# Starting the attention stage: loads ahead of its setup, the values' table on another engine, first tables through four banks

**Profiler page.** One profiled execution on the slowest core, in us unless ns is written; L12 is line 12 of the kernel. 1 busy time (PEld: TensorE's weight loads), 2 busy tenths in 40 slices (PEclk: granted clock), 3 DMA queues, 4 the chain that ended last, 5 costly groups with the idle time before them and its releaser, 6 DMA issues. The chain is left out here.

```text
span 6839.8 us, 161890 instructions
## 1 busy us (share of the span) xinstructions
PE 6234.7 (91%) x66892; PEld 3426.6 (50%) x66892; DVE 4326.1 (63%) x9393; ACT 3341.3 (49%) x5811; POOL 1240.5 (18%) x1295
## 2 busy tenths in 40 slices
PE   5777799999999999999999999999999999858887
PEld 2433355555555555555555555555555555436554
DVE  4555466666666666666666666666666666468885
ACT  2333255555555555555555555555555555512222
POOL 2333011111111111111111111111111111123333
PEclk8898699999999999999999999999999999979998
DMA  3444212222222222122222122222222221034443
GB/s 96 150 140 145 37 34 34 37 40 35 34 37 34 35 33 34 34 41 37 36 33 35 34 34 33 34 33 39 38 36 37 34 34 30 16 102 144 134 127 101
DMA packets 285132, 377.63 MB, mean 55 GB/s; under 512 B 135199, under 2 KB 220417, under 8 KB 271621
## 3 DMA queue, kind: packets, MB, share of 16 engines
q1 hardware_dynamic: 272132, 342.40, 23.1%
q0 software_dynamic: 12288, 25.21, 1.5%
HBM read 244.04 MB, written 129.62 MB: 55 GB/s over the span
## 5 line engine op out<-in xcount | busy, mean ns | idle before, releaser
L1085 DVE TENSOR_REDUCE tmax<-pp 128x1 f32<-128x512 f32 x4096 | 2773.4, 686 | 827.8 <-PE pp L876 770.9
L1050 ACT ACTIVATE prob<-pp 128x512 f32<-128x512 f32 x4096 | 2378.5, 597 | 1272.2 <-DVE pp L1121 815.9
L876 PE MATMUL pp<-kpk,qpk 96*128 96x512 bf16 (+7 forms) x5632 | 1607.1, 330 | 51.9 <-DVE tmax L1085 25.2
L886 PE MATMUL pp<-qpk,kpk 98*128 98x512 bf16 (+7 forms) x5632 | 1609.4, 331 | 40.7 <-PEq L960 19.6
L1121 DVE TENSOR_TENSOR pp<-pp,dt 128x160 f32<-128x160 f32 (+2 forms) x2560 | 800.8, 313 | 877.5 <-PE pp L886 869.2
L1161 POOL COPY dt<-prob 128x768 f32<-128x768 f32 (+2 forms) x640 | 434.0, 678 | 4463.1 <-PE pp L898 4463.1
L898 PE MATMUL pp<-prob,vs 128*17 128x512 f32 (+3 forms) x11264 | 1090.2, 487 | 0.6 <-issue 0.3
L886 PEld LDWEIGHTS pp<-qpk,kpk 98*128 98x128 bf16 (+1 forms) x5632 | 492.3, 100 | 814.8 <-ACT prob L1050 560.4
L847 PE MATMUL pp<-qpk,rkp 96*128 96x64 bf16 (+1 forms) x6144 | 776.6, 282 | 55.3 <-PEq L835 39.8
L876 PE MATMUL pp<-identb,dt 128*32 128x32 bf16 (+1 forms) x5632 | 805.2, 203 | 0.0
L876 PEld LDWEIGHTS pp<-kpk,qpk 96*128 96x128 bf16 (+1 forms) x5632 | 528.7, 100 | 549.5 <-DVE tmax L1085 372.9
(11 more groups left out here) (143 smaller groups left out, 4717.3 us busy)
## 6 DMA issues: line engine op xcount, KB each, us to landing
qpk<-q_parts SPq DMA_DIRECT2D x384, 128.0 KB
kpk<-k_parts SPq DMA_DIRECT2D x384, 128.0 KB, 7.1
xin<-in_L_attn_x_dram SPq DMA_DIRECT2D x32, 1024.0 KB, 5.7
rb<-recip_by_head SPq DMA_DIRECT2D x256, 128.0 KB, 2.7
q_parts<-part SPq DMA_DIRECT2D x96, 256.0 KB, 2.2
k_parts<-part SPq DMA_DIRECT2D x96, 256.0 KB, 2.3
v_by_block<-vout SPq DMA_DIRECT2D x128, 128.0 KB, 1.7
rb<-v_by_block SPq DMA_DIRECT2D x64, 256.0 KB, 7.2
```

The source lines that it names most:

```text
L876: mm = pe.matmul(o, l, r, start=(n == 0), stop=(n == len(mms) - 1), skip_group_check=True)
L886: mm = pe.matmul(out[:, lo - c * CH:hi - c * CH], kpk[0:rows, b3, at:at + P], qpk[0:rows, b4, h * S + lo:h * S + hi], start=(n == 0), stop ...
L1050: act.activation(prob[:, q % RING * HB + t % HB], bank(ST_BANKS[t % 3]), ACT.Exp, scale=SCALE).then_inc(exp_ok, 1)
L1085: v.tensor_reduce(tmax[:, t // NC, t % NC:t % NC + 1], bank(S_BANKS[t % 2]), AX, ALU.max).then_inc(s_free, 1)
```

**Timings so far.**

- median of three runs: 6846.11 us (6841.18 to 6854.78)
- profiled execution: 6841.53 us
- its span: 6839.8 us
- TensorE busy: 6234.7 us, 91%
- VectorE busy: 4326.1 us, 63%
- ScalarE busy: 3341.3 us, 49%
- GpSimd busy: 1240.5 us, 18%
- mean granted clock of TensorE: 0.954

**Computes.**

```python
rel_idx = jnp.clip(pos[None, :] - pos[:, None], -MAX_REL, MAX_REL) + MAX_REL
rel_k = rel_k_emb[rel_idx]
rel_v = rel_v_emb[rel_idx]
scores = jnp.einsum('bihd,bjhd->bhij', Q, K) * inv_sqrt_dk
scores = scores + jnp.einsum('bihd,ijd->bhij', Q, rel_k) * inv_sqrt_dk
attn = jax.nn.softmax(scores, axis=-1)
ctx = jnp.einsum('bhij,bjhd->bihd', attn, V)
ctx = ctx + jnp.einsum('bhij,ijd->bihd', attn, rel_v)
```

**Modification.** The loads of q for groups 0 and 1 and of k for group 0 are issued in the setup, behind the three loads of constants and ahead of the wait for the split keys' table. The subtraction that finishes `rvt` moves from VectorE, in the setup, to GpSimd, in the attention, behind the values of the first two groups; TensorE waits for it behind the first scores. The first 24 tables go through banks 4, 5, 6 and 7 in turn; the later ones still through bank 7 alone.

```diff
+def load_q(sp, dr, w, g, b4):
+
+    for n, part in enumerate(Q_PARTS):
+        sp.dma_start(w["qpk"][n * DK:(n + 1) * DK, b4], dr["q"][part, bass.ds(g * DK, DK)]).then_inc(w["q_in"][b4], 16)
+    sp.dma_start(w["qpk"][ROWS:C_ROWS, b4], dr["c"][:, bass.ds(g * HB, HB)].rearrange("r h t -> r (h t)")).then_inc(w["q_in"][b4], 16)
+
+
+def load_k(sp, dr, w, g, b3):
+
+    for n, part in enumerate(K_PARTS):
+        sp.dma_start(w["kpk"][n * DK:(n + 1) * DK, b3], dr["k"][part, bass.ds(g * DK, DK)]).then_inc(w["k_in"][b3], 16)
...
+            for g in range(UNIT):
+                load_q(sp, dr, w, g, g)
+            load_k(sp, dr, w, 0, 0)
             sp.wait_ge(split, 1)
...
-            for r, (lo, hi) in enumerate(((0, XA), (XA, XW))):
-                done(v.tensor_tensor(w["rvt"][:, lo:hi], w["rvt"][:, lo:hi],
-                                     rvb[:, r].unsqueeze(1).broadcast_to([P, hi - lo, DK]), ALU.subtract))
+            v.wait_ge(split, 1)
...
+        EARLY_BANKS = (4, 5, 6, 7)
...
         @blk.sync
         def _(sp):
-            for g in range(UNIT):
-                load_q(sp, g, g)
-            load_k(sp, 0, 0)
             for g in range(UNIT, Q_BUFS):
-                load_q(sp, g, g)
+                load_q(sp, dr, w, g, g)
             for g in range(1, K_BUFS):
-                load_k(sp, g, g)
+                load_k(sp, dr, w, g, g)
             sp.sem_inc(vraw_free, 1)
...
-            def table(f, b4):
+            def table(f, b4, banks=(SPARE,)):
 
 
                 q = qpk[0:ROWS, b4:b4 + UNIT].rearrange("r s (h j a) -> r a (s h) j", h=HB, a=P)
@@ -833,9 +834,9 @@
                     for b in range(b4, b4 + UNIT):
                         pe.wait_ge(q_in[b], 16 * (len(Q_PARTS) + 1))
                         pe.sem_inc(q_in[b], -16 * (len(Q_PARTS) + 1))
-                else:
-                    pe.wait_ge(dt_ok, f)
-                out = bank(SPARE).rearrange("p (x h j) -> p x h j", h=UNIT * HB, j=NB)
+                if f >= len(banks):
+                    pe.wait_ge(dt_ok, f - len(banks) + 1)
+                out = bank(banks[f % len(banks)]).rearrange("p (x h j) -> p x h j", h=UNIT * HB, j=NB)
...
-                table(f, 0)
+                table(f, 0, EARLY_BANKS)
             pe.wait_ge(dt_ok, DF)
             pe.sem_inc(dt_ok, -DF)
...
             pe.wait_ge(ones_ok, 2)
+            pe.wait_ge(rvt_ok, 2)
...
-                src = bank(SPARE).rearrange("p (x h j) -> p h j x", h=UNIT * HB, j=NB)
+                src = bank(banks[f % len(banks)]).rearrange("p (x h j) -> p h j x", h=UNIT * HB, j=NB)
...
-                table_out(f, 0)
+                table_out(f, 0, EARLY_BANKS)
...
+            for r, (lo, hi) in enumerate(((0, XA), (XA, XW))):
+                pool.tensor_tensor(w["rvt"][:, lo:hi], w["rvt"][:, lo:hi],
+                                   w["rvb"][:, r].unsqueeze(1).broadcast_to([P, hi - lo, DK]), ALU.subtract
+                                   ).then_inc(rvt_ok, 1)
```

More of the change, by code:

```diff
@@ L713, in attend @@
         S_BANKS, ST_BANKS, RELV_BANK, SPARE = (2, 3), (6, 4, 5), 4, 7
-        q_in, k_in = [sem(f"q_in{i}") for i in range(Q_BUFS)], [sem(f"k_in{i}") for i in range(K_BUFS)]
+        EARLY_BANKS = (4, 5, 6, 7)
+        q_in, k_in = w["q_in"], w["k_in"]
         v_in, vraw_free = sem("v_in"), sem("vraw_free")
@@ L729, in attend @@
         d_full, dt_ok, pool_base = sem("d_full"), sem("dt_ok"), sem("pool_base")
-        bufs_free, ones_ok = sem("bufs_free"), sem("ones_ok3")
+        bufs_free, ones_ok, rvt_ok = sem("bufs_free"), sem("ones_ok3"), sem("rvt_ok")
         dve_step, pool_step, act_step = sem("dve_step3"), sem("pool_step3"), sem("act_step3")
         blk = ctx.enter_context(nc.Block())
[L734 to L743, removed]
         def load_v(sp, g):
@@ L815, in step @@
                     if left >= 4:
-                        load_q(sp, g + 4, i % Q_BUFS)
+                        load_q(sp, dr, w, g + 4, i % Q_BUFS)
                     load_v(sp, g + 2)
                     if left >= 3:
-                        load_k(sp, g + 3, i % K_BUFS)
+                        load_k(sp, dr, w, g + 3, i % K_BUFS)
             run_steps(sp, step)
@@ L1007, in _, with table_out @@
         def _(act):
-            def table_out(f, b4):
+            def table_out(f, b4, banks=(SPARE,)):
                 act.wait_ge(d_full, f + 1)
@@ L1717, in build @@
                      kpk=sb("kpk", [C_ROWS, K_BUFS, HB * S], BF16), rkp=sb("rkp", [ROWS, TA + TB], BF16),
-                     rvt=sb("rvt", [P, XW, DK]), rvb=sb("rvb", [P, 2, DK]))
+                     rvt=sb("rvt", [P, XW, DK]), rvb=sb("rvb", [P, 2, DK]),
+                     q_in=[c2.enter_context(nc.semaphore(f"q_in{i}")) for i in range(Q_BUFS)],
+                     k_in=[c2.enter_context(nc.semaphore(f"k_in{i}")) for i in range(K_BUFS)])
             setup_attend(nc, io, dr, w)
```

**Forecast.** The prediction took the table stage, run once with every step on the path, as what the change shortens: 19 + 4 + about 2 = 25 us, giving 6821 us, range 6811 to 6833.

**After the run.** The kernel needs nearly the same time, 0.45% less.

The changed kernel takes 6812.21 us (median of 7 executions, 6804.95 to 6819.3), the kernel before 6843.26 us (median of 7, 6832.08 to 6854.78): ratio 0.9955, 95% interval 0.9943 to 0.9966, so 23 to 39 us faster.

What follows compares the result with a forecast made beforehand.

Steps and rivals of the forecast that it cites:

- The subtraction: Setup: moving it to GpSimd takes 3.5 us off VectorE, nearly worth nothing; on GpSimd it is hidden, wanted only near 765.
- the tables' own stretch: First 24 tables: four banks let TensorE not wait, 0.87 us a table, 40.4 us to about 21.5, 19 us saved.
- The start: Setup to first table: early q loads save only some 4 of 15 us, since key copies queue behind q and k.
- The step that failed: Setup's queue: q and k need 18 us from 673, copies land near 692, tables start near 694.
- The rate of 137 GB/s: Start of the stage before the change: 1.65 MB of q taken to load in 15 us at this rate.
- the way to a loss: Setup: early loads hold up the rvt transfer and key copies by more than 23 us; kernel ends at 6850 us.
- the unlikely branch, one in three: Scores: the clock may rise earlier, VectorE's 0.69 us a tile then holds 64 tiles, saving up to 8 us; one in three.
- the 2 us: Last part of the forecast sum, about 2 us, beside 19 and 4.

**Why the prediction was right on the time, and where its terms missed.**

**The main cause is the tables' own stretch.** The first 24 tables of products went through one PSUM bank, so that TensorE's eight matmuls (1.05 us) and ScalarE's eviction (0.60 us) took turns, 1.74 us a table. With four banks they overlap, a full table takes 0.89 us, and the stretch from the first table to the first score fell from 40.7 to 21.5 us. With the banks alone put into the kernel before, that stretch was 21.5 us too, and in twelve executions the kernel ran at 0.9973 of its time (0.9963 to 0.9983), some 18 us less. A first timing of it, five executions, had given 0.9948 (0.9931 to 0.9966), more than the stretch explains. The forecast was 40.4 to 21.5 us, 19 us saved: right, and for the reason given. What holds the stage now is TensorE, busy in 20.7 of the 21.5 us, against 13.9 us of evictions on ScalarE. Its 192 pairs of a weight load and a matmul start 0.098 us apart where the matmul has 56 columns and 0.111 us apart where it has 64, as they did within a table before. Every load has 128 columns, so the load alone does not set this pace; what does was not tested. By the Trainium skill ("TensorE: Matmul & The Clock Gate", section "LDWEIGHTS (loading the stationary operand)") the nanoseconds of a load are its number of columns divided by 1.2, which is 107 for 128 columns. The trace agrees for the shortest of these loads, 0.103 us, while most are on record with 0.122 to 0.127 us, and the pairs start closer together than 107 ns in the narrower tables.

**Two banks were enough.** The prediction did not ask how many are needed. A round through one bank takes 1.74 us and a table 0.89 us of TensorE, so two in turn already hide the round: with banks 6 and 7 alone the stretch took 21.7 us, against 21.5 with four.

**The start was mis-sized: 4 us forecast, 7 us found.** The mechanism was foreseen: q no longer has to be waited for in the new stage, 15 us, but the six small key copies that end the setup stand behind 2.4 MB of q and k. From the setup's first load to the first table took 33.8 us, and 26.3 us with the change (7.5 us less; 6.9 us less with the early loads alone). The step that failed is the time at which the queue would be empty. The prediction let q begin some 8 us behind the first load, when the values' table had landed, gave q and k 18 us at 137 GB/s, had the copies land 27 us behind the first load and the tables start 2 us later. In the trace 225 GB/s already flow between 7 and 9 us behind the first load, the last of the table and the first of q together, then from 143 to 168 GB/s, and the engines run dry after some 23 us. The last copy lands after 25.5 us, and the first matmul follows it by 0.8 us. Of the 3 us of the miss, 1.7 us lie in the queue and 1.2 us behind it. The rate of 137 GB/s was also read as q's: 1.65 MB at that rate are 12 us, and 15 us of it are 2.05 MB, q with a part of k (k's first load landed 0.4 us before the first matmul).

That the copies wait for the bytes ahead of them was shown by issuing k's six loads behind them: the stretch fell to 23.2 us. It does not follow the time at which the copies are issued: in the three profiles with k ahead of them and the subtraction on GpSimd they were issued 13.2, 15.0 and 16.4 us behind the first load, and the tables began after 26.3, 26.9 and 25.5 us. The prediction also named, as the way to a loss, that the early loads hold up the values' table. It landed 8.9 to 12.9 us behind the first load in the five profiles with early loads, and 8.0 to 8.9 us in the three without. The split of the keys' table waits for it, and so does the issue of the copies, but with the queue ahead of them full this did not show in the start of the tables. By the Trainium skill ("DMA: Bandwidth & Descriptors", section "Queues, rings and completion order") each transfer engine takes up descriptors in the order of its ring. The trace agrees: the copies land 9.8 us after their issue (median), where they took 1.8 us with nothing in front of them.

**The subtraction is hidden wherever it stands.** It was forecast to be worth nearly nothing. On VectorE, with the early loads, it ends 9.9 us before the change of stage, and the setup is 0.6 us longer than with the whole change, within the 25.5 to 26.9 us of the profiles without it. On GpSimd it takes 6.80 us and ends at 729.7, well before TensorE wants it, past 761.

**The clock did not rise sooner: the unlikely branch, one in three, did not come.** Rows of the changed kernel (length, then PE, PEld, DVE, ACT, POOL, then clock, DMA share, GB/s):

```profile
715.00:730.00 15.00, 13.42 (x53) 4.46 (x52) 12.28 (x20) 0.00 (x0) 10.81 (x6) 0.50 0.08 17
730.00:745.00 15.00, 13.35 (x51) 4.20 (x50) 12.17 (x19) 0.00 (x0) 0.00 (x0) 0.50 0.00 0
...
774.00:776.00 2.00, 2.00 (x11) 0.17 (x9) 0.88 (x2) 0.60 (x1) 0.00 (x0) 0.50 0.00 0
776.00:778.00 2.00, 2.00 (x17) 1.01 (x14) 1.34 (x4) 0.60 (x2) 0.71 (x1) 0.93 0.00 0
778.00:780.00 2.00, 1.85 (x18) 0.49 (x15) 2.00 (x5) 1.47 (x3) 0.00 (x0) 1.00 0.00 0
```

The scores ran at half clock, as before, and took 57.2 us against 57.0. The first step began at 766.0, and the clock rose 10 us into it; before, the step began at 796.2, and the clock rose 11 us into it:

```profile
804.00:806.00 2.00, 2.00 (x11) 0.17 (x9) 1.13 (x2) 0.60 (x1) 0.00 (x0) 0.50 0.00 0
806.00:808.00 2.00, 2.00 (x13) 0.66 (x9) 0.73 (x2) 0.50 (x1) 0.71 (x1) 0.66 0.00 0
```

**The sum.** 25 us were forecast, 6821 us: 19 for the tables, 4 for the start and about 2 that hung on the subtraction and on the chance of an earlier clock. The terms came out at 19.2 for the tables, 7.5 for the start, -0.2 for the scores: 26.5 us. That the sum is off by 1.5 us only is in part luck, as the start was 3.5 us too small and the 2 us did not come. The first timing had 31 us (23 to 39), and its 6812.21 us lie at the lower end of the 6811 to 6833 that were given; the second, in five rounds beside the banks alone, had 23 us (12 to 30). 26 lies in both. The 4 us that the first shows above it lie within its interval and need no cause in the change: in the pair of traces the projections were 3.8 us and the steps of the loop 5.8 us shorter, with the same instructions, and the steps vary from 5179.5 to 5197.4 us over eight profiles, seven of which have all or a part of the change. The one of the kernel before has 5195.1 us, the changed kernel 5189.3 us and 5197.4 us. Why they vary is left open, and one profile of the kernel before is too few to say that the change leaves them alone to within a few us.

**What to carry to other kernels.**

In a stage that runs once with nothing beside it, let two engines that hand over one buffer have a second one: the period falls from their sum to the longer of them. Divide the round trip by the longer part to see how many buffers that takes; here it was two, and two more gave 0.1 us. When loads are moved ahead, look at what stands behind them in the same queue, and put small copies that end a stage before large loads that are wanted later. Here this took another 3 us off the start. A gain of a few us in a kernel of 6800 is read from the stretch that it changes, as two timings of one kernel, the one with the banks alone, came out at 0.9948 and 0.9973.

**What the runs showed of the hardware.**

- TensorE shows as busy in 20.7 of the 21.5 us of the tables, without a gap, and then for 0.87 to 0.89 of three stretches of 15 us of the scores, and its granted clock stayed at 0.50 (1.2 GHz) throughout. It rose to 1.00 (2.4 GHz) only in the first step, 10 and 11 us into it in the traces of the two kernels.
- In a stream of weight loads of 128 columns, each with its matmul, at the clock of 0.50, the pairs started 0.098 us apart with matmuls of 56 columns and 0.111 us apart with 64.
- The loads of q and k, each to 16 partitions, filled the 16 transfer engines (share 0.95 to 1.09) at 143 to 168 GB/s, while the values' table, to all 128 partitions, reached 401 GB/s. By the Trainium skill ("SBUF — State Buffer", section "Door 1: The DMA port swizzle") the rate hangs on how many of SBUF's 16 ports the partitions of a transfer reach, and 16 partitions reach four of them. The trace agrees in the direction; its rate is above the 104 GB/s that the page measured for 16 partitions in one transfer of 1 MiB. Here transfers to different strips of 16 follow each other; whether that is the reason was not tested.
- A full queue lengthened the landing of six 13.9 KB copies from 1.8 to 9.8 us, with no change in the copies.
